# Normalised token tiles turned by transposing DMAs in place of TensorE transposes

### What is the reference?

```python
xn = layernorm(x)                                   # no scale, no shift
qkv = silu(xn @ w_qkv.T);  q, k, v = split per head
# linear attention with decay per head, in blocks of the sequence
o = q_decay * q @ kv + ((q @ k.T) * diag_decay) @ v
kv = block_decay * kv + (k * k_decay).T @ v
o = norm_w * o * rsqrt(mean(o * o) + 1e-6)
s = (sigmoid(xn @ w_gate.T) * o) @ w_out.T
W = einsum((sigmoid(pweight) - sigmoid(nweight)), exps * sigmoid(mask_weight)) * scale
g = silu(xn @ W.T + bias)
out = x + s * g
```

### What was edited?

ScalarE no longer copies from PSUM; it issues one transposing DMA for each token tile, which reads the tile `xntok` (128 tokens x 2048 features, bf16) and writes its 16 turned blocks straight into `xnT`. The transposes on TensorE, the semaphores between them and the copies, and the aliases of `pO` and `pSS` go. A "v" group, and the normalisation that reuses an `xntok` buffer, wait on the DMA's own semaphore, one for each buffer. The places in the lists stay as they were.

```diff
-    pX = [pO[:].bitcast(BF16), pSS[:].bitcast(BF16)]
...
+    d_xt = [sem(f"d_xt{i}") for i in range(2)]
...
     def tensor_program(e):
-        def x_transposes(tt):
-            e.wait_ge(v_xn, tt + 1)
-            if tt > 0:
-                e.wait_ge(a_xev, 2 * tt)
-            for half in range(2):
-                for s in range(8):
-                    fc = half * 8 + s
-                    i = e.transpose(pX[half][:, s * 128:(s + 1) * 128],
-                                    xntok[tt % 2][:, fc * 128:(fc + 1) * 128], id_bf[:])
-                i.then_inc(pe_x, 1)
-
...
-                if h == 0 and c == 0:
-                    e.wait_ge(a_xev, 2 * NTT)
...
-        x_transposes(0)
-        x_transposes(1)
         for G, (kind, a, b) in enumerate(GROUPS):
             if kind == "v":
                 if a == 0:
-                    e.wait_ge(a_xev, 2 * (b + 1))
+                    e.wait_ge(d_xt[b % 2], 16 * (b // 2 + 1))
...
             for kind, a, b in order[G]:
-                if kind == "x":
-                    x_transposes(a)
-                elif kind == "k":
+                if kind == "k":
...
         def token_norm(tt):
             e.wait_ge(g_rstd, tt + 1)
             if tt >= 2:
-                e.wait_ge(pe_x, 2 * (tt - 1))
+                e.wait_ge(d_xt[tt % 2], 16 * (tt // 2))
...
     def scalar_program(e):
-        def x_evict(tt):
+
+        def x_turn(tt):
             xv = xnT[:].rearrange("p (c t) -> p c t", t=T)
-            for half in range(2):
-                e.wait_ge(pe_x, 2 * tt + half + 1)
-                e.copy(out=xv[:, half * 8:(half + 1) * 8, tt * 128:(tt + 1) * 128],
-                       in_=pX[half].rearrange("p (s t) -> p s t", t=128)).then_inc(a_xev, 1)
+            e.wait_ge(v_xn, tt + 1)
+            e.dma_start_transpose(out=xv[:, :, tt * 128:(tt + 1) * 128],
+                                  in_=xntok[tt % 2][:]).then_inc(d_xt[tt % 2], 16)
...
-        x_evict(0)
-        x_evict(1)
+        x_turn(0)
+        x_turn(1)
...
                 if kind == "x":
-                    x_evict(a)
+                    x_turn(a)
```

More of the change, by code:

```diff
@@ L249, in build_program @@
     d_out = [sem(f"d_out{i}") for i in range(4)]
-    pe_x = sem("pe_x")
     pe_proj = sem("pe_proj")
@@ L286, in build_program @@
     a_bias = sem("a_bias")
-    a_xev = sem("a_xev")
     a_proj = sem("a_proj")
```

### What did one profiled run look like?

One profiled execution on the slowest core, in us unless ns is written; L12 is line 12 of the kernel. 1 busy time (PEld: TensorE's weight loads), 2 busy tenths in 40 slices (PEclk: granted clock), 3 DMA queues, 4 the chain that ended last, 5 costly groups with the idle time before them and its releaser, 6 DMA issues.

```text
span 1476.5 us, 21506 instructions; the slowest of 8 cores (1471.9 to 1476.5 us)
## 1 busy us (share of the span) xinstructions
PE 1435.1 (97%) x7736; PEld 695.6 (47%) x7736; DVE 735.0 (50%) x1244; ACT 507.1 (34%) x590; POOL 134.1 (9%) x372
## 2 busy tenths in 40 slices
PE   2999999999999999999999999999999999999998
PEld 1555544544454454455544444545444444444443
DVE  4673567655556664457665455565322322322324
ACT  4433344454434444345445444542211011011010
POOL 4551000001000000100000010000000000000000
PEclk9999999999999999999999999999999999999999
DMA  9921777576867757867678587562143343343341
GB/s 220 280 95 26 122 119 132 107 133 117 136 112 125 140 97 128 145 122 131 108 127 146 112 140 129 101 136 90 29 140 101 103 139 102 104 138 102 106 123 57
DMA packets 46471, 177.90 MB, mean 120 GB/s; under 512 B 5280, under 2 KB 13472, under 8 KB 34080
## 3 DMA queue, kind: packets, MB, share of 16 engines
q0 software_dynamic: 20736, 109.06, 44.0%
q1 hardware_dynamic: 25632, 67.47, 13.8%
HBM read 260.40 MB, written 25.17 MB: 193 GB/s over the span
## 4 chain that ended last, share of the span: by engine, by line
PE 92%; DVE 3%; DMA 2%; issue 1%; POOL 1%; SPq 0%; DVEq 0%; ACT 0%; POOLq 0%; ACTq 0%
PE pP L411 72%; PE pP L407 14%; DMA xtile<-x 2%; DVE kv_f L476 1%; PE pTR L335 1%; PE pSS L376 1%; PE pO L370 1%; PE pSC L354 1%; PE pKV L346 1%; PE pO L368 1%; DVE sT L489 1%; DVE pnr L508 0%; DVE wacc L443 0%; PE pO L325 0%; PE pSS L325 0%
## 5 line engine op out<-in xcount | busy, mean ns | idle before, releaser
L411 PE MATMUL pP<-xnT,wsl 128*128 128x512 bf16 x4096 | 915.2, 379 | 0.0
L411 PEld LDWEIGHTS pP<-xnT,wsl 128*128 128x128 bf16 x4096 | 396.3, 98 | 452.8 <-issue 0.6
L718 ACT ACTIVATE pnr<-pnr 128x2048 bf16<-128x2048 bf16 x128 | 243.9, 1906 | 107.5 <-DMA pnr<-pn 107.5
L411 PE MATMUL pP<-O_sb,wsl 128*128 128x512 bf16 x1024 | 223.5, 379 | 0.0
L602 DVE TENSOR_TENSOR s<-pP,rsq_rep 128x512 f32<-128x512 f32 x64 | 44.2, 691 | 270.2 <-PE pP L411 270.2
L697 ACT ACTIVATE g_t<-pP,biasW 128x512 bf16<-128x512 f32 x64 | 44.0, 688 | 366.0 <-PE pP L411 366.0
L407 PE MATMUL pP<-wsl,xnT 128*128 128x512 bf16 x768 | 168.2, 379 | 0.0
L411 PEld LDWEIGHTS pP<-O_sb,wsl 128*128 128x128 bf16 x1024 | 100.2, 98 | 120.8
L407 PEld LDWEIGHTS pP<-wsl,xnT 128*128 128x128 bf16 x768 | 74.6, 98 | 87.8
L476 DVE SCALAR_TENSOR_TENSOR kv_f<-kv_f,bd,pKV 128x128 f32<-128x128 f32 x224 | 77.6, 347 | 76.2 <-PE pKV L346 57.1
L508 DVE TENSOR_TENSOR pnr<-pnr 128x2048 bf16<-128x2048 bf16 x64 | 78.1, 1220 | 46.5 <-ACT pnr L718 46.5
(11 more groups left out here) (91 smaller groups left out, 891.3 us busy)
## 6 DMA issues: line engine op xcount, KB each, us to landing
pnr<-pn POOLq DMA_DIRECT2D x64, 1024.0 KB, 10.2
wsl<-wproj POOLq DMA_DIRECT2D x48, 512.0 KB, 11.7
xtile<-x SPq DMA_DIRECT2D x16, 1024.0 KB, 16.1
xT_fc<-xT SPq DMA_DIRECT2D x16, 1024.0 KB, 6.5
outT<-outb SPq DMA_DIRECT2D x64, 256.0 KB, 2.5
wffn_scr<-wst SPq DMA_DIRECT2D x64, 128.0 KB, 2.2
wsl<-wffn_scr SPq DMA_DIRECT2D x16, 512.0 KB, 7.0
wsl<-wout POOLq DMA_DIRECT2D x16, 512.0 KB, 5.2
```

The lines of the kernel that those rows point to most:

```text
L411: i = e.matmul(pP[G % 3][:], wsl[w % NW][:, c * 128:(c + 1) * 128], rhs[:, c * T + b * 512:c * T + (b + 1) * 512], start=(c == 0), stop=(c ...
L718: e.activation(out=half, in_=half, func=AF.Tanh, scale=0.5).then_inc(a_pn, 1)
```

### How fast was the old version?

| What | Value |
|---|---|
| time, median of 3 (range) | 1477.73 us (1477.66 to 1477.82) |
| the profiled execution: its time; span of its slowest core | 1478.26 us; 1476.5 us |
| TensorE matmul busy | 1435.1 us, 97% |
| VectorE, ScalarE, GpSimd busy | 735.0, 507.1, 134.1 us |
| DMA moved | 177.90 MB, mean 120 GB/s |
| granted TensorE clock, all cores | 0.999 to 1.0 |
| transposes of x (L325) | 256, in runs of 8 that take 0.45 us |
| ScalarE copies of them (L655) | 32, median 1.01 to 1.03 us |
| ScalarE eviction of a "v" group (L680) | 64, mean 0.593 us |

### Did it help?

Change in run time: +4.4%.

The kernel takes 1541.19 us (median of 4 runs, 1540.34 to 1544.74) against 1477.78 us before: the ratio is 1.0435, with a 95% interval of 1.0414 to 1.0455, so it is 63 us slower. The profiled execution has a span of 1543.2 us on its slowest core and of 1512.8 us on its fastest; before, the eight cores lay between 1471.9 and 1476.5 us. So the fastest core lost some 40 us, and up to 30 us more came on top on other cores. Executions in which one die ran longer at a lower clock, one of these four and some of the kernel before among them, are left out of all ratios.

A forecast was written before the change was run, and what follows sets the result against it. The prediction took TensorE to bound the kernel where the change acts; transfer waits, net of the 14.4 us of transposes removed, cost 8.75 us a block over about 3.5 blocks, +31 us, giving 1509 us, range 1482 to 1575 us.

The forecast's parts named there:

- one mean latency L of 9 us: Time a tile's transposing transfer takes to land, put at 9 us on the mean; beyond some 2.8 us TensorE waits.
- the first two tiles still hide behind the arrival of the weights: At the kernel's start, the first two tiles' transfers cost nothing extra, leaving about 3.5 blocks to pay.
- the 8.75 us a block: Predicted loss per block of four tiles in the first head's stretch, for about 3.5 blocks: +31 us.
- The sum for a block, 2L + 18.5 us against 27.75 us: Four v-groups, k and q per four tiles: two full transfer waits, about 2L + 18.5 us, against 27.75 us before.
- break-even at L of 4.6 us: Transfer latency, about 4.6 us, at which a block of four tiles takes as long as before the change.
- the chain of waits from 44 us on as almost wholly TensorE's: In the first head's stretch, from 44 us on, the chain of waits runs almost wholly through TensorE.
- the 14.4 us of transposes: TensorE's transposes for 16 token tiles in the first head's stretch, 0.90 us each, taken off the chain of waits.
- nothing later gives the loss back: After the first head's stretch nothing has slack to recover the loss, since TensorE stays full to the end.

### Why was the prediction wrong?

The direction was right, the size was not: 1509 us with a range of 1482 to 1575 us was forecast, +31 us, and +63 us was measured.

The main cause of the slowdown is the starving of the transposing transfers while the loads of x and weights drain; it falls on every core, and the first block of four tiles, where most of it lies, lost 29 of the fastest core's 40 us. The DMA engines deal their turns by packet: in 14 us of that time the weights' queue had 321 packets, the x queue 323 and the transposing queue 320, and with only tiles 4 to 15 turned by DMA x and the transposing queue had 143 and 140 in 3 us. But a weight packet lasts 0.37 us, an x packet 0.34 us, a transposing one 0.02 us, and a tile needs 2080 of them. So the first tile landed 34.6 us after issue, against 4.2 us on idle engines, and TensorE began its v-groups at 55 us. With only tiles 0 to 3 turned by DMA the kernel was 44 us slower, with only tiles 4 to 15 19 us, with only tiles 8 to 15 4 us.

The step that failed is the estimate of one mean latency L of 9 us from a transfer's issue to its landing, the same for about 3.5 blocks of four tiles, together with the claim that the first two tiles still hide behind the arrival of the weights. The weights no longer come last: TensorE waited for them until 33 us before, and now waits for the tile until 55 us. Of the 8.75 us a block that was summed, the first block lost 29 us even on the fastest core, the second 6, the third 5 and the last gained 0.8. The mean was taken from plain transfers, 7.0 us for 512 KB and 16.1 us for 1 MB in traffic. The loads beside the first tile moved 3.7 KB (weights) and 7.4 KB (x) a packet; the transposing transfer had as many turns with 252 bytes each. Holding back the loads of x from tile 3 on and of the first slabs until tiles 0 and 1 were turned brought these two from 30 to 35 us down to about 7.5 us, but moved a landing of 30 us to tile 2: the first block ended no sooner, and the fastest core took 1512 to 1513 us as with the change alone. The starving was moved, not removed.

The sum for a block, 2L + 18.5 us against 27.75 us with a break-even at L of 4.6 us, was right in its difference where L is known: in the last block L is 4.25 us, the sum gives 27.0, a gain of 0.75, and the fastest core gained 0.8 (28.2 us after 29.0). It left out one wait: the two buffers of normalised tiles are now held until the transfer has landed, 4.4 us rather than 0.9 us of transposes, so VectorE normalises later, and behind it the first head's state update that TensorE waits for. On the fastest core that update began 21.4 us after block 3's start instead of 17.8 us: 3.6 of the block's 5 us. With tiles 8 to 15 alone it is 3.7 us, nearly all of the 4 us that remain there. The prediction had read the chain of waits from 44 us on as almost wholly TensorE's; from 87.9 to 106.6 us it ran through VectorE and GpSimd, and there this loss came in. It also put the issue at nothing: that of tile 2 held ScalarE's queue for 5.57 us on the slowest core, and the next eviction, with the issue of tile 3 behind it, came 3.89 us later; no run tells what this costs by itself.

That the 14.4 us of transposes would leave TensorE's chain was right; that time was given back as waits. That nothing later gives the loss back was right: from the second head on the slowest core takes 1324.4 us as against 1322.0 us.

Three parts of the size were not foreseen. First, behind the long waits TensorE was slower: the group behind the wait for tile 2 took 5.40 us in place of 3.45, and in 74 to 78 us, where it ran, the granted clock was 0.50, its lower level of 1.2 GHz in place of 2.4. The first v-group took 6.46 us, but 6.43 us before, too.

Second, the time is that of the slowest of eight cores: the fastest was 40 us slower, the others up to 30 us more. On single cores the transposing packets were slow for a time, which is not the starving: on core 6 of the change they took 96 ns instead of 22 ns, tile 3 landed after 35.1 us, and the span was 1537.0 us. With only tiles 0 to 3 by DMA one core had packets of 86 ns, a landing of 28.5 us and a span of 1520.1 us, another 22 ns and 1503.8 us. Why the packets are slower on some cores at some times stays open.

Third, in the profiled execution the slowest core was granted 0.81 of its clock, between the two levels, in most of the time from 86 to 242 us, with 4.20 us a group; 118 us of matmuls at that clock cost up to some 22 us (an estimate, 118 x 0.19). It is not needed for the outcome, as core 6 without it had 1537.0 us, but the slowest core's loss by block holds it.

### What carries over to other kernels?

A transfer of many small packets should be costed by turns, not by bytes: look at what the other queues hold in that stretch, count its packets, share them over the 16 engines, and multiply by the time that one packet of each busy queue takes. Here that gives 2080 / 16 x (0.37 + 0.34 + 0.02) = 95 us while both loads last; the tile landed after 34.6 us because they ended. Before work is moved from an engine to the DMA queues, read their busy share in the very stretch, tile by tile; what is free on idle engines (4 us here) may take 35 us while inputs stream in. And the source buffer of a transfer is held until it lands, so check who waits for that buffer.

### What was not expected of the hardware?

- Three busy queues had packet counts within 1% of one another (321, 323, 320) in 14 us, though their bytes stood as 1.18 to 2.38 to 0.08 MB. That a DMA engine goes round its queues by packet is stated by the Trainium skill, "DMA: Bandwidth & Descriptors", "Queues, rings and completion order", and these counts agree.
- Issuing a transposing transfer held ScalarE's queue for 1.3 to 2 us on idle engines and for up to 27.9 us in traffic. With the loads held back, ScalarE stood idle for 30.40 us before a v-group's eviction whose matmuls had ended at 40.24 us; 25.64 us of it was one such issue, and the eviction came at 69.16 us.
- On single cores, while loads ran beside them, transposing packets took 86 to 106 ns instead of 22 ns, and the packets of the loads were slower too (607 instead of 327 ns for weights). The cause is not known.
